# Transposes of input, queries and keys by DMA instead of TensorE in an attention and expert layer

## The diff under test

From the second batch on (`n > 0`), SyncE issues transposing DMAs from SBUF to SBUF: four of 128 x 256 for the input, four of 128 x 1024 for queries and keys together (`qT` and `kT` become halves of one tile `qkT`), and four of 128 x 512 for the queries with the maxima. The transposes and copies of these batches are left out on TensorE and ScalarE. The first batch keeps them. The consumers wait for the DMAs' semaphores, queries and keys tile by tile. SyncE's loop over the batches is written out.

```diff
@@ fill_tables
-    early = {8: ["xT"], 10: ["logits"], 12: ["qk0", "route"], ...
+    early = {10: ["logits"], 12: ["qk0", "route"], ...
-    for where, name in (((0, 0), "kT01"), ((0, 0), "kT23"), ((1, 1), "qT01"), ((1, 1), "qT23"), ((10, 0), "vaug")):
-        gaps[where].append(name)
+    gaps[10, 0].append("vaug")
...
-    gaps[UNITS - 1, 1] += ["m01", "m23"]
@@ layer
-        qT = sb("qT", [P, NG, S], F16)
-        kT = sb("kT", [P, NG, S], F16)
+        qkT = sb("qkT", [P, 2 * NG, S], F16)
+        qT, kT = qkT[:, 0:NG, :], qkT[:, NG:2 * NG, :]
@@ block.sync
+            def turn_x(n):
+                sp.wait_ge(xn_done, n + 1)
+                sp.wait_ge(xnT_copied, n)
+                sp.wait_ge(aux_out, aux_no(n - 1, "v23"))
+                for t in range(NT):
+                    sp.dma_start_transpose(xnT_next[:, :, t * P:(t + 1) * P], xn[:, t, :]).then_inc(xnT_in, 16)
+
+            def turn_qk(n):
+                sp.wait_ge(s2_full, EXPS * n)
+                for t in range(NT):
+                    sp.wait_ge(rope_done, NT * n + t + 1)
+                    sp.dma_start_transpose(qkT[:, :, t * P:(t + 1) * P],
+                                           qkpad[:, t, :, :].rearrange("p h c -> p (h c)")).then_inc(qkT_in[t], 16)
+
+            def turn_q_with_max(n, i):
+                sp.wait_ge(max_done, NMAX * n + NG * (i + 1))
+                sp.dma_start_transpose(qT[:, :, i * P:(i + 1) * P],
+                                       qkpad[:, i, 0:NH, :].rearrange("p h c -> p (h c)")).then_inc(qm_in, 16)
@@ send_c
                 sp.wait_ge(c_out, 16 * (n + 1))
+                if not first:
+                    turn_qk(n)
                 for q in range(4):
+                    if not first and q in (1, 3):
+                        for i in (q - 1, q):
+                            turn_q_with_max(n, i)
                     if first:
                         sp.wait_ge(w_lo, W_PARTS)
                     else:
@@ block.sync, body
-            def body(b, more):
+            def body(b, more, ahead):
                 if more:
                     send_c(b + 1, False)
+                if ahead:
+                    turn_x(b + 2)
                 sp.wait_ge(out_taken, 3 + 2 * b)
...
             send_c(0, True)
-            with sp.Fori(0, B - 2) as b:
-                load_x(b + 2)
-                body(b, True)
-            for b in range(B - 2, B):
-                body(b, b < B - 1)
+            turn_x(1)
+            for b in range(B):
+                if b < B - 2:
+                    load_x(b + 2)
+                body(b, b < B - 1, b < B - 2)
@@ VectorE, take_xnT
-                dve.wait_ge(aux_out, aux_no(n, "xT"))
+                if isinstance(n, int) and n == 0:
+                    dve.wait_ge(turn_out, TURN_NO["xT"])
+                else:
+                    dve.wait_ge(xnT_in, 16 * NT * n)
@@ TensorE, prepare
                 if name == "logits":
+                    if first:
+                        pe.wait_ge(turn_out, TURN_NO["xT"])
+                    else:
+                        pe.wait_ge(xnT_in, 16 * NT * n)
+                        pe.wait_ge(max_done, NMAX * n)
@@ TensorE, scores_for_max
-                if k == 0:
-                    pe.wait_ge(aux_out, aux_no(n, "qT23"))
+                if isinstance(n, int) and n == 0:
+                    if k == 0:
+                        pe.wait_ge(turn_out, TURN_NO["qT23"])
+                elif k % NG == 0:
+                    pe.wait_ge(qkT_in[i], 16 * n)
@@ TensorE, scores
                 if q == 0:
-                    pe.wait_ge(aux_out, aux_no(b, "m01"))
-                if q == 2 * 8:
-                    pe.wait_ge(aux_out, aux_no(b, "m23"))
+                    pe.wait_ge(max_done, NMAX * (b + 1))
+                    if isinstance(b, int) and b == 0:
+                        pe.wait_ge(turn_out, TURN_NO["m23"])
+                    else:
+                        pe.wait_ge(qm_in, 16 * NT * b)
```

More of the change, by code:

```diff
@@ L44 @@
 VW = 32
-AUX = ["xT", "qk0", "qk1", "qk2", "qk3", "cT", "v01", "v23", "kT01", "kT23", "qT01", "qT23", "m01", "m23"]
+AUX = ["qk0", "qk1", "qk2", "qk3", "cT", "v01", "v23"]
 NAUX = len(AUX)
 AUX_NO = {name: k + 1 for k, name in enumerate(AUX)}
-AUX_BANK = {"kT01": 2, "kT23": 3, "qT01": 2, "qT23": 3, "m01": 0, "m23": 1}
-AUX_FREED_BY = {"qk0": "logits", "qk1": "qk0", "qk2": "qk1", "qk3": "qk2", "cT": "qk3", "v01": "cT",
-                "v23": "v01", "qT01": "kT01", "qT23": "kT23"}
+AUX_FREED_BY = {"qk0": "logits", "qk1": "qk0", "qk2": "qk1", "qk3": "qk2", "cT": "qk3", "v01": "cT", "v23": "v01"}
+TURN = ["xT", "kT01", "kT23", "qT01", "qT23", "m01", "m23"]
+TURN_NO = {name: k + 1 for k, name in enumerate(TURN)}
+TURN_BANK = {"xT": 1, "kT01": 2, "kT23": 3, "qT01": 2, "qT23": 3, "m01": 0, "m23": 1}
+TURN_FREED_BY = {"qT01": "kT01", "qT23": "kT23"}
 MAXES = [(i, g) for i in range(NT) for g in range(NG)]
@@ L64, in fill_tables @@
 def fill_tables():
-    early = {8: ["xT"], 10: ["logits"], 12: ["qk0", "route"], 14: ["qk1", "rope0"], 16: ["qk2", "rope1"],
+    early = {10: ["logits"], 12: ["qk0", "route"], 14: ["qk1", "rope0"], 16: ["qk2", "rope1"],
              18: ["qk3", "rope2"], 20: ["rope3"], 22: ["cT"], 26: ["v01"], 29: ["v23"]}
@@ L85 @@
 AHEAD = ["ahead0", "ahead1", "ahead2", "ahead3"]
-ALL_FILLS = ["ln0", "ln1"] + [name for names in STEP_FILLS for name in names] + [name for e in range(UNITS) for gap in range(3)
-                                                               for name in FILLS[e, gap] if name not in AHEAD]
+FIRST_FILLS = ["ln0", "ln1", "xT"] + [name for names in STEP_FILLS for name in names] + [
+    "kT01", "kT23", "qT01", "qT23", "vaug"] + list(range(NMAX)) + ["m01", "m23"]
 def layer(nc, x, qw, kw, vw, ow, gate_w, w_gate, w_up, w_down, sw_gate, sw_up, sw_down,
@@ L191, in layer @@
         aux_full, aux_out = sem("aux_full"), sem("aux_out")
+        turn_full, turn_out = sem("turn_full"), sem("turn_out")
+        xnT_in, qm_in = sem("xnT_in"), sem("qm_in")
+        qkT_in = [sem(f"qkT_in{t}") for t in range(NT)]
         lg_full, lg_out, lg_exp, rt, c_done = (sem(n) for n in ("lg_full", "lg_out", "lg_exp", "rt", "c_done"))
@@ L389, in evacuate @@
                 act.wait_ge(aux_full, aux_no(n, name))
[L390 to L394, removed]
+                if name[:2] == "qk":
                     act.activation(qk16[:, int(name[2]), :], aux[:, 1, :], ACT.Copy).then_inc(aux_out, 1)
@@ L403, in evacuate, with evacuate_turned @@
                     act.activation(cT[:, :], aux[0:E, 1, :], ACT.Copy).then_inc(aux_out, 1)
+            def evacuate_turned(name):
+                act.wait_ge(turn_full, TURN_NO[name])
+                turned = aux16[TURN_BANK[name]]
+                if name == "xT":
+                    act.activation(xnT_next[:, :, :].rearrange("p k s -> p (k s)"), turned, ACT.Copy).then_inc(turn_out, 1)
                 else:
@@ L406, in evacuate @@
                     g = 0 if name.endswith("01") else 2
-                    act.activation(dst[:, g:g + 2, :].rearrange("p g s -> p (g s)"), aux16[AUX_BANK[name]],
-                                   ACT.Copy).then_inc(aux_out, 1)
+                    act.activation(dst[:, g:g + 2, :].rearrange("p g s -> p (g s)"), turned, ACT.Copy).then_inc(turn_out, 1)
             def task(n, name):
@@ L412, in task @@
                     evacuate(n, name)
+                elif name in TURN_NO:
+                    evacuate_turned(name)
                 elif name == "vaug":
@@ L490, in _ @@
             act.activation(ows[:, :, :], ow16[:, :, :], ACT.Copy, scale=WS).then_inc(ow_ready, 1)
-            for name in ALL_FILLS:
+            for name in FIRST_FILLS:
                 if name == "vaug":
@@ L718, in _, with turn, prepare @@
             mm = nc.tensor.matmul
-            def prepare(n, name, first):
-                bank = AUX_BANK.get(name, 1)
-                freed = AUX_FREED_BY.get(name)
[L724 to L729, removed]
+            def turn(name):
+                bank = TURN_BANK[name]
+                if name == "xT":
+                    pe.wait_ge(xn_done, 1)
+                    for k in range(KD):
+                        for t in range(NT):
+                            last = nc.tensor.transpose(aux16[bank][:, k * S + t * P:k * S + (t + 1) * P],
+                                                       xn[:, t, k * P:(k + 1) * P], id16[:, :])
+                else:
+                    if name == "kT01":
+                        pe.wait_ge(rope_done, NT)
+                    if name in TURN_FREED_BY:
+                        pe.wait_ge(turn_out, TURN_NO[TURN_FREED_BY[name]])
+                    if name == "m01":
+                        pe.wait_ge(max_done, NMAX)
+                    head = NH if name[0] == "k" else 0
+                    g0 = 0 if name.endswith("01") else 2
+                    for o in range(2):
+                        for t in range(NT):
+                            h0 = head + 4 * (g0 + o)
```

(21 more changed lines are left out.)

## The computation

```python
xn = _layernorm(x)
# attention, 16 heads of 16, causal
Q, K, V = xn @ qw, xn @ kw, xn @ vw            # split in heads; rope on Q and K
weights = softmax(Q @ K.T / 16 - 1e10 * (1 - mask))
attn = merge_heads(weights @ V) @ ow
# 16 experts, top 8 of 16 by a sigmoid router on normalised inputs, and a shared expert
combine = topk_weights(sigmoid(l2norm(xn) @ l2norm(gate_w).T))
routed = sum_e combine[:, e] * ((silu(xn @ w_gate[e]) * (xn @ w_up[e])) @ w_down[e])
shared = (silu(xn @ sw_gate) * (xn @ sw_up)) @ sw_down
out = x + attn + routed + shared
```

## The kernel as it stood

| | |
|---|---|
| time, median of 3 | 819.37 us (818.17 to 820.94) |
| the profiled execution | 818.64 us, span in the trace 816.9 us |
| TensorE (PE) busy | 745.2 us, 91% |
| VectorE (DVE) busy | 524.3 us, 64% |
| ScalarE (ACT) busy | 474.1 us, 58% |
| GpSimd (POOL) busy | 462.8 us, 57% |
| granted TensorE clock | 0.996 of full |
| DMA | 50.03 MB, the main queue 17.8% of 16 engines |
| chain of waits that ended last | PE 67%, ACT 12%, DVE 10%, issue 8% |

### One profiled run, no edit

One profiled execution on the slowest core, in us unless ns is written; L12 is line 12 of the kernel. 1 busy time (PEld: TensorE's weight loads), 2 busy tenths in 40 slices (PEclk: granted clock), 3 DMA queues, 4 the chain that ended last, 5 costly groups with the idle time before them and its releaser, 6 DMA issues.

```text
span 816.9 us, 16787 instructions
## 1 busy us (share of the span) xinstructions
PE 745.2 (91%) x6114; PEld 411.4 (50%) x6114; DVE 524.3 (64%) x942; ACT 474.1 (58%) x734; POOL 462.8 (57%) x434
## 2 busy tenths in 40 slices
PE   3655999989999999999999999999999899998997
PEld 1421365635556365644656355553656355552665
DVE  5691759855787739856698548857598556840321
ACT  2694853398235962388434973379533982368432
POOL 4176357644676447653675546754576436653675
PEclk9999999999999999999999999999999999999999
DMA  7602211210121102120112102121112101211000
GB/s 211 198 1 112 109 54 52 95 62 2 51 103 51 53 6 96 52 103 2 51 58 96 53 0 95 59 77 27 51 51 93 48 2 51 103 52 39 2 1 26
DMA packets 25480, 50.03 MB, mean 61 GB/s; under 512 B 2912, under 2 KB 19184, under 8 KB 21360
## 3 DMA queue, kind: packets, MB, share of 16 engines
q1 hardware_dynamic: 25456, 49.73, 17.8%
HBM read 45.27 MB, written 4.46 MB: 61 GB/s over the span
## 4 chain that ended last, share of the span: by engine, by line
PE 67%; ACT 12%; DVE 10%; issue 8%; POOL 2%; ACTq 0%; DMA 0%; DVEq 0%; POOLq 0%
PE psum L877 18%; PE psum L861 13%; PE psum L869 12%; PE psum L828 6%; ACT probs L429 6%; DVE qkpad L610 4%; PE psum L814 4%; PE psum L789 3%; PE psum L840 2%; PE psum L786 2%; PE psum L770 2%; PE psum L887 2%; DVE psum L608 2%; ACT qT L407 1%; DVE xn L538 1%
## 5 line engine op out<-in xcount | busy, mean ns | idle before, releaser
L340 POOL TENSOR_TENSOR act<-act,cbc 128x512 f32<-128x512 f32 x136 | 172.7, 1270 | 187.0 <-DVE act L639 187.0
L444 ACT ACTIVATE act<-psum 128x512 f32<-128x512 f32 x136 | 81.3, 597 | 272.2 <-PE psum L861 272.2
L610 DVE TENSOR_REDUCE qkpad<-psum 128x4 f16<-128x512 f32 (+3 forms) x128 | 190.3, 1494 | 31.9 <-PE psum L789 29.8
L877 PE MATMUL psum<-wd,hhi 128*128 128x256 f16 x1088 | 186.6, 274 | 0.7 <-POOL hlo L344 0.7
L429 ACT ACTIVATE probs<-psum 128x1024 f32<-128x1024 f32 (+3 forms) x256 | 169.6, 711 | 23.3 <-PE psum L814 19.7
L344 POOL TENSOR_TENSOR hlo<-act,hhi 128x512 f16<-128x512 f32 x136 | 157.1, 1155 | 18.6 <-ACT hhi L450 18.6
L639 DVE SCALAR_TENSOR_TENSOR act<-psum,act 128x512 f32<-128x512 f32 x136 | 93.8, 690 | 90.4 <-PE psum L869 87.6
L331 POOL TENSOR_SCALAR_AFFINE_SELECT probs<-probs 128x512 f32<-128x512 f32 x128 | 90.5, 710 | 104.3 <-ACT probs L429 103.5
L877 PE MATMUL psum<-wd,hlo 128*128 128x256 f16 x544 | 148.3, 273 | 0.0
L861 PE MATMUL psum<-xnT,wg 128*128 128x512 f16 x544 | 139.8, 379 | 0.0
L869 PE MATMUL psum<-xnT,wu 128*128 128x512 f16 x544 | 139.8, 379 | 0.0
(11 more groups left out here) (104 smaller groups left out, 728.6 us busy)
## 6 DMA issues: line engine op xcount, KB each, us to landing
cbc<-c_scratch SPq DMA_DIRECT2D x32, 1024.0 KB, 4.7
out_y<-mT SPq DMA_DIRECT2D x16, 256.0 KB, 2.3
xn<-in_L_attn_x SPq DMA_DIRECT2D x8, 256.0 KB, 3.2
cbc<-in_L_ffn_w_down SPq DMA_DIRECT2D x1, 2048.0 KB, 10.0
xres<-in_L_attn_x SPq DMA_DIRECT2D x8, 256.0 KB, 2.8
c_scratch<-cT SPq DMA_DIRECT2D x8, 32.0 KB, 1.6
qkvw<-in_L_attn_qw SPq DMA_DIRECT2D x1, 128.0 KB, 2.6
qkvw<-in_L_attn_kw SPq DMA_DIRECT2D x1, 128.0 KB, 2.5
```

The source lines that it names most:

```text
L340: pool.tensor_tensor(a, a, cbc[:, e, :], ALU.mult).then_inc(h_done, 1)
L610: dve.tensor_reduce(qkpad[:, i, 4 * g:4 * g + 4, HD], max_banks(n, k)[:, :, 0:P * (i + 1)], AX_X, ALU.max).then_inc(max_done, 1)
L877: last = mm(out_t[t], h[:, e % 4, tok], wd[:, part, e, :], start=False, stop=(e == UNITS - 1 and h is hlo), skip_group_check=True)
```

## A guess before measuring

It took TensorE through the seventeen experts, and ScalarE's exponentials from the next batch's first scores on, as the bound. 2.1 + 0.5 + 1.0 - 0.6 = 3.0 us a batch, 21 us in seven: 819.4 to 798 us, range 782 to 842.

## Measured

The edit saved 1.4% of the run time.

| | before | changed |
|---|---|---|
| time, median of 20 runs each | 821.3 us (816.61 to 825.63) | 809.52 us (805.3 to 823.82) |
| ratio, 95% interval | | 0.9856 (0.9825 to 0.9887) |
| the profiled execution's span | 816.9 us | 807.9 us |
| TensorE, ScalarE busy | 745.2, 474.1 us | 726.7, 431.4 us |

The kernel is 1.4% faster. The ratio leaves out three slow runs of the changed kernel (820.49, 821.78 and 823.82 us), which lie more than 1.5% above its fastest. TensorE lost 18.5 us of busy time and ScalarE 42.7 us, but the time fell by about 12 us. The waits of the changed kernel name the two places where an engine stood still for a transposing DMA (columns: who waited for whom, us in total, times, longest).

A forecast was written before the change was run, and what follows sets the result against it.

The forecast's parts named there:

- the turned input has 8.4 us for its four DMAs: Before the logits: input normalised at 259.19, needed at 267.55, so four DMAs of 64 KB were expected to cause no wait.
- The last transposes: Queries with the maxima, last maximum to first score: the DMA path starts the score 0.6 us later than today's 3.4 us.
- the margin added to it: For the last transposes: a plain 256 KB store lands after 2.3 us; four was taken for a transposing DMA, an estimate.
- Queries and keys: Expert stage: two groups of 16 transposes at 1.06 us leave saturated TensorE, 2.1 us a batch, all of it counting.
- a smoother start: Start of the expert stage: four ScalarE copies of keys and queries go, where units wait in turn, 0.5 us a batch.
- Copy of the turned input between exponentials: ScalarE's copy of the turned input, 1.02 us between exponentials, is removed: 1.0 us a batch.
- The rival: Transposing DMA several times slower, say 10 us for 128 KB: 5 us lost a batch, 854 us; slower given 0.28.

## Afterwards

### Why the prediction was right in direction and where its sum missed

The direction was right. The sum per batch came out near, by luck, since errors in it made up for each other, and the total was about twice what was measured: the forecast was 798 us, 21 us off, and the change took off about 12 us (ratio 0.9856). That is under 2%, which counts as the same here, an outcome that had been given a chance of 0.05.

**Main cause of the measured outcome.** The change gains 3.69 us in the period of a batch (93.93 to 90.24 us between router products), some 26 us in seven, and loses about 13 us once, in the second batch. There the transposing DMAs for the input stood in SyncE's queue behind four broadcasts of 1 MB, which wait for the prepared weights. The transposes were issued late, at 76.85 us though the input was ready at 63, and landed after 7.9 to 10.9 us instead of 2.4, and TensorE stood for 11.2 us. With these four DMAs issued ahead of the broadcasts and nothing else changed, the kernel took 798.68 us (four runs) instead of 809.52, and its profiled span fell from 807.9 to 795.0 us: the router products of the second batch started 11.3 us earlier, and the rest of that batch was 1.7 us shorter. In the two profiled executions before and after the change the account closes: 26 us less 13 is 13, and one stretch at half clock, of which the last section tells, took 3.85 us of it; their spans differ by 9.0 us. Issued behind one of the four broadcasts instead of all, the stall was 3.9 us. The Trainium skill (DMA: Bandwidth & Descriptors, section "Two DMAs through the same engine are not ordered") says that within one queue of one DMA engine, descriptors start in order though they are pipelined. The three landing times, 2.4 us with nothing ahead, at most 5.1 us behind 1 MB and 7.9 to 10.9 behind 4 MB, fit that. So do the batches in the middle: a transpose of 128 KB issued right behind a broadcast of 1 MB landed after 5.4 us, the last one of the batch, with nothing ahead, after 2.4.

```profile
308.14 0.35 SPq L299 DMA_DIRECT2D cbc<-c_scratch  x1
308.53 15.39 SPq L281 DMA_TRANSPOSE qkT<-qkpad  x2
...
DMA to landing us min/median/max: 5.4/5.4/5.4
```

(Timeline of SyncE's queue in the changed kernel; the last line is for the first of the two transposes alone.)

**The step that failed: the turned input has 8.4 us for its four DMAs, "so I expect no wait".** It was read from a batch in the middle, where the normalised input is ready 8.4 us before the logits. There it held: the waits show 0.4 us in the third batch and none after it. For the first issue it failed, with 11.2 us, though the input was ready 14 us before the old start of the logits. What counted was what SyncE does ahead of it, in order, and that differs in the first pass: it waits until the weights are ready and then moves 4 MB at once. The order of the issues stood in the diff.

**The last transposes: sign wrong.** The prediction gave a transposing DMA of 128 KB four microseconds, and so put the first score 0.6 us later. No row gave that figure. The DMA landed 2.4 us after its issue, and the score starts 2.55 us after the last maximum instead of 3.44: a gain of 0.9 us. With this part alone put back on TensorE and ScalarE the period rose by 1.2 us. The plain store of 256 KB with its 2.3 us, which stood in the profile, was the better guide than the margin added to it. The Trainium skill (DMA: Bandwidth & Descriptors, section "Latency and other measured facts") gives an effective bandwidth of 261 GB/s for a transposing DMA that isn't contiguous; by it 128 KB would move in 0.5 us, an estimate. The trace's 2.4 us is mostly a cost that does not go with size, since 64 KB of input take 2.4 us too; from 128 to 256 KB it rises by 0.9 us, more than the 0.5 by that figure.

**Queries and keys: right in kind, too large.** Forecast 2.1 us of TensorE and 0.5 us of a smoother start, measured 1.72 us in the trace and 1.8 us with this part alone put back. The 1.06 us of a group of 16 transposes counts the tail of the last one; the next instruction starts after 0.89 us. The 0.5 us had no row behind it, and TensorE was busy without a gap in that stretch.

**Copy of the turned input between exponentials: right in kind, somewhat large.** Forecast 1.0 us. The stretches around it gave 0.70 us ahead of the logits and 0.40 us behind them, of which 0.3 us hang on the last transposes too (with those back on TensorE the first of the two stretches was 9.08 us instead of 8.76). What the two parts that were put back alone leave of the 3.69 us is 0.7 us (3.69 less 1.2 and 1.8). No run puts this part back alone, or the writing out of SyncE's loop, so that the 0.7 us are the copy's is not shown.

**The rival, a transposing DMA several times slower than a plain one**, didn't come about: 2.4 us for 64 KB or 128 KB and 3.3 us for 256 KB with nothing large ahead, against 2.4 us for a plain store of 256 KB. Its price, 854 us, lay outside the stated range of 782 to 842, which therefore did not cover the way to a slower kernel that the prediction held strongest. The sum of the terms per batch, 3.0 us forecast and 3.69 measured, came out near because a wrong sign and sizes too large made up for each other.

### What to carry to other kernels

When a transfer is moved onto a queue, read what stands ahead of it there in every pass, the first and the last too, and not only in a steady one: a queue that works in order hands on every wait and every megabyte of what precedes. Take the worth of instructions removed from a busy engine from start to start of its neighbours, not from durations in the rows. A transposing DMA from SBUF to SBUF is a fair exchange for a TensorE transpose and a copy where some 3 us are free between producer and consumer; even on the path it beat them here by 0.9 us. Count the issue as well where several follow each other: in the kernel with the early transposes the four for the input were issued 1.3 us apart, from 65.5 to 69.4 us, and the last landed 2.4 us after its issue, so the four needed 6.3 us, where one needs 2.4.

### What the runs showed of the hardware

SyncE is held for 1.2 to 1.3 us by each transposing DMA that it issues, against about 0.4 us for a plain one, whether it moves 64, 128 or 256 KB. Source lines of the changed kernel, transposes of 128 KB, 64 KB and 256 KB each and plain broadcasts of 1 MB:

```profile
L281 SPq DMA_TRANSPOSE qkT<-qkpad x28: 1189/1193/1197, 127.0 to 715.6; - x28
...
L268 SPq DMA_TRANSPOSE xnT_next<-xn x28: 1175/1247/3138, 76.9 to 630.8; - x28
...
L275 SPq DMA_TRANSPOSE qkT<-qkpad x28: 1237/1335/1340, 109.5 to 659.9; - x28
...
L299 SPq DMA_DIRECT2D cbc<-c_scratch x32: 319/390/730, 74.7 to 716.8; - x32
```

The columns are minimum, median and maximum in ns. The 3138 is one of the four that were issued right behind 4 MB of broadcasts.

After its wait in the second batch TensorE ran at half speed for a while, and how long differed between two traced kernels. In the changed kernel, after a wait of 11.2 us, the same pair of products of 512 columns is slow and then fast:

```profile
94.06 1.03 PE L808 MATMUL psum<-qkvw,xnT_next 128*128 128x512 f16 x2
...
95.86 0.60 PE L808 MATMUL psum<-qkvw,xnT_next 128*128 128x512 f16 x2
```

In the kernel that issues the input's transposes behind the first of the four broadcasts, after a wait of 3.9 us, four products of 256 columns:

```profile
103.23 1.03 PE L815 MATMUL psum<-qkvw,xnT_next 128*128 128x256 f16 x4
```

In the changed kernel the products are slow from 88.8 to about 95 us; in the other, the four products still take 1.03 us at 103 us, where they take 0.61 in the changed kernel, and speed comes back only near 109 us, though TensorE was busy without a gap from 85 us on. That lengthened the way from logits to the first gate product from 23.8 to 31.2 us. In both stretches the granted clock is shown as 1.00, so the durations have to be read and not the column; the change is by half, which is the step between 1.2 and 2.4 GHz. The Trainium skill (TensorE: Matmul & The Clock Gate, section "What's actually happening") gives these two as the states that one sees, and says that the count of slow products at a kernel's start varies by run. The durations fit the two levels; that the length varies from run to run of one kernel is not shown here, since the two traces are of different kernels. Elsewhere the column does show it: in the profiled run of the changed kernel the granted clock fell to 0.50 for some 10 us near 640 us, with TensorE busy for 4.37 of the 5 us before it.

```profile
639.00:644.00 5.00, 5.00 (x28) 0.92 (x26) 4.69 (x19) 3.81 (x7) 1.10 (x2) 0.50 0.00 0
```

(Columns: stretch, its length, busy time of TensorE, its weight loads, VectorE, ScalarE and GpSimd, granted clock, DMA share, GB/s.) That batch took 25.18 us from logits to first gate product instead of 21.33, so one such stretch costs 3.85 us, which is as much as the change gains in a batch. The profiled execution of the kernel before shows none. The runs with the early transposes, with the maxima on TensorE and with queries and keys on TensorE show one such lengthening each. What brings it on stays open.
